# Attention b: the values are weighed in one 512-column accumulation, a step later, and the projections around it move

## The edit

The values of step `s - 1` are weighed in one accumulation of 12 matmuls of 512 columns at the beginning of step `s`, behind the projection of q for step `s + 1`. The values of a batch are always projected in the pair's first step, behind k. The output projection of the pair before moves from the beginning of the pair's first step (or a pass's end) to behind the transposes of tiles 2 and 3 of that step. The turns of the two PSUM banks, and the programs of ScalarE, VectorE and GpSimd, follow. Splitting the output weights of a new pass moves to that pass's first step. At the end, one weighing and one output projection are left behind the loop.

```diff
@@ uses
             uses += [("q", s + 1)] if s + 1 < ALL else []
-            uses += [("o", p, b - 1, t) for t in range(TPB)] if h == 0 and b > 0 else []
             uses += [("k", s + 1)] if s + 1 < ALL else []
-            uses += [("v", p, b, i) for i in range(2)] if h == 0 and b > 0 else []
...
+            uses += [("v", p, b, i) for i in range(2)] if h == 0 and s > 0 else []
+            uses += [("o", *divmod(s // PAIR - 1, B), t) for t in range(TPB)] if h == 0 and s > 0 else []
+        uses += [("o", PASSES - 1, B - 1, t) for t in range(TPB)]
@@ TensorE, weigh_values
-                    toks = slice(half * TOK // 2, (half + 1) * TOK // 2)
-                    pe.wait_ge(s_t.sem, s_t.at(s, 2 * half + 1))
...
+                    pe.wait_ge(s_t.sem, s_t.at(s, TPB - 1))
+                    pe.wait_ge(s_pj.sem, s_pj.at("v", p, b, 1))
+                    pe.wait_ge(s_olo.sem, s_olo.at(s - 2))
...
                     terms = [y for j in range(TPB) for y in products([x[:, j, h * D:(h + 1) * D] for x in v2],
-                                                                     [x[:, j, toks] for x in pt])]
...
+                                                                     [x[:, j, :] for x in pt])]
+                    matmuls(pe, b_o[s % 2][:, :], terms).then_inc(s_pv.sem)
@@ TensorE, the loop over steps
                     if s + 1 < ALL:
                         project("q", s + 1)
-                    if h == 0 and b > 0:
-                        project_out(p, b - 1)
+                    if s > 0:
+                        weigh_values(s - 1)
                     turn_probs(s, 0)
                     turn_probs(s, 1)
                     scores(s, (2, 3))
                     if s + 1 < ALL:
                         project("k", s + 1)
-                    late = h == 0 and b > 0
-                    if late:
+                    if h == 0 and s > 0:
                         values(p, b)
-                    else:
-                        weigh_values(s, 0)
                     if ahead:
                         turn_ahead(s, 0)
                     turn_probs(s, 2)
                     turn_probs(s, 3)
                     if ahead:
                         turn_ahead(s, 1)
+                    if h == 0 and s > 0:
+                        project_out(*divmod(s // PAIR - 1, B))
                     if s + 1 < ALL:
                         scores(s + 1, (0, 1))
                     if ahead:
                         turn_ahead(s, 2)
-                    if late:
-                        weigh_values(s, 0)
-                    weigh_values(s, 1)
-                    if ahead:
                         turn_ahead(s, 3)
-                    if s % STEPS == STEPS - 1:
-                        if p + 1 < PASSES:
-                            values(p + 1, 0)
-                        project_out(p, B - 1)
+                weigh_values(ALL - 1)
+                project_out(PASSES - 1, B - 1)
@@ VectorE, the loop over steps (low parts, and the adds of the output projection)
                     if s + 1 < ALL:
                         project("q", s + 1)
-                    if h == 0 and b > 0:
-                        project_out(p, b - 1)
+                    if s > 0:
+                        weigh_values(s - 1)
...
                     if s % STEPS == STEPS - 2 and p + 1 < PASSES:
                         low(p + 1, 0)
                         low(p + 1, 1)
+                    if h == 0 and s > 0:
+                        project_out(*divmod(s // PAIR - 1, B))
                     if s + 1 < ALL:
                         maxima(s + 1, (0, 1))
                         normalise(s + 1, (0, 1))
...
-                    weigh_values(s)
```

More of the change, by code:

```diff
@@ L1353, in attention_b_phase @@
             uses += [("q", s + 1)] if s + 1 < ALL else []
-            uses += [("o", p, b - 1, t) for t in range(TPB)] if h == 0 and b > 0 else []
             uses += [("k", s + 1)] if s + 1 < ALL else []
-            uses += [("v", p, b, i) for i in range(2)] if h == 0 and b > 0 else []
-            if s % STEPS == STEPS - 1:
-                uses += [("v", p + 1, 0, i) for i in range(2)] if p + 1 < PASSES else []
-                uses += [("o", p, B - 1, t) for t in range(TPB)]
+            uses += [("v", p, b, i) for i in range(2)] if h == 0 and s > 0 else []
+            uses += [("o", *divmod(s // PAIR - 1, B), t) for t in range(TPB)] if h == 0 and s > 0 else []
+        uses += [("o", PASSES - 1, B - 1, t) for t in range(TPB)]
         turn = {u: i for i, u in enumerate(uses)}
@@ L1446, in _ @@
                         scale(1)
+                    if s % STEPS == 0 and p > 0:
+                        low(p, 3)
                     if s % STEPS == 0 and 0 < p < PASSES - 1:
@@ L1450, in _ @@
                         low(p + 1, 2)
-                    if s % STEPS == STEPS - 1 and p + 1 < PASSES:
-                        low(p + 1, 3)
             @block.tensor
@@ L1494, in turn_probs, with weigh_values @@
                     ins.then_inc(s_tp.sem)
-                def weigh_values(s, half):
+                def weigh_values(s):
                     p, b, h = of(s)
-                    toks = slice(half * TOK // 2, (half + 1) * TOK // 2)
-                    pe.wait_ge(s_t.sem, s_t.at(s, 2 * half + 1))
[L1500 to L1504, removed]
+                    pe.wait_ge(s_t.sem, s_t.at(s, TPB - 1))
+                    pe.wait_ge(s_pj.sem, s_pj.at("v", p, b, 1))
+                    pe.wait_ge(s_olo.sem, s_olo.at(s - 2))
+                    if p == 0 and h == 1 and b + 1 < B:
+                        pe.wait_ge(norm.s_lo.sem, norm.s_lo.at((b + 2) * TPB - 1))
                     terms = [y for j in range(TPB) for y in products([x[:, j, h * D:(h + 1) * D] for x in v2],
-                                                                     [x[:, j, toks] for x in pt])]
-                    ins = matmuls(pe, b_o[s % 2][:, toks], terms)
-                    if half == 1:
-                        ins.then_inc(s_pv.sem)
+                                                                     [x[:, j, :] for x in pt])]
+                    matmuls(pe, b_o[s % 2][:, :], terms).then_inc(s_pv.sem)
                 def project_out(p, b):
@@ L1661, in _ @@
                             high(p + 1, n)
+                    if s % STEPS == 0 and p > 0:
+                        high(p, 3)
                     if s + 1 < ALL:
@@ L1665, in _ @@
                         turn_ahead(s, 2)
-                    weigh_values(s)
-                    if ahead:
                         turn_ahead(s, 3)
-                    if s % STEPS == STEPS - 1 and p + 1 < PASSES:
-                        values(p + 1, 0)
-                        high(p + 1, 3)
+                weigh_values(ALL - 1)
             @block.vector
```

## What the kernel has to compute

```python
def _L0_attn_b_ref(x, wq_codes, wq_scales, bq, ...):
    B, S, D = x.shape
    q = _mxfp4_matmul(x, wq_codes, wq_scales) + bq
    k = _mxfp4_matmul(x, wk_codes, wk_scales) + bk
    v = _mxfp4_matmul(x, wv_codes, wv_scales) + bv
...
    scores = jnp.einsum('bqhd,bkhd->bhqk', q, k) / jnp.sqrt(jnp.float32(HEAD_DIM))
    attn = jax.nn.softmax(scores, axis=-1)
    out = jnp.einsum('bhqk,bkhd->bqhd', attn, v).reshape(B, S, NUM_HEADS * HEAD_DIM)
    return _mxfp4_matmul(out, wo_codes, wo_scales) + bo
```

## Where the time went without the edit

| | us |
|---|---|
| time, median of 3 runs (3059.44 to 3060.11) | 3060.08 |
| profiled execution, its own time | 3060.52 |
| its span | 3058.7 |
| TensorE (PE) busy in the span | 2787.2 |
| VectorE (DVE) busy | 1858.3 |
| ScalarE (ACT) busy | 1395.5 |
| GpSimd (POOL) busy | 709.3 |

### One profiled run, no edit

One profiled execution on the slowest core, in us unless ns is written; L12 is line 12 of the kernel. 1 busy time (PEld: TensorE's weight loads), 2 busy tenths in 40 slices (PEclk: granted clock), 3 DMA queues, 4 the chain that ended last, 5 costly groups with the idle time before them and its releaser, 6 DMA issues. The chain is left out here.

```text
span 3058.7 us, 44701 instructions
## 1 busy us (share of the span) xinstructions
PE 2787.2 (91%) x15405; PEld 2362.1 (77%) x15405; DVE 1858.3 (61%) x3808; ACT 1395.5 (46%) x3377; POOL 709.3 (23%) x660
## 2 busy tenths in 40 slices
PE   6789799889988994999688999999999999998999
PEld 5677687777777873788477888888888888886887
DVE  5676666666666675443356766666666666665432
ACT  4556556556555565323234444444444444443321
POOL 2445455545545550000111201010101010000000
PEclk8999999999999996899888999999999999999999
DMA  4113211211222203200201302020202010003000
GB/s 167 57 63 110 70 63 66 80 63 63 83 70 69 70 1 114 114 1 1 66 1 21 77 8 49 8 49 8 49 8 49 8 49 8 1 1 114 15 17 25
DMA packets 73007, 149.46 MB, mean 49 GB/s; under 512 B 6304, under 2 KB 39632, under 8 KB 72528
## 3 DMA queue, kind: packets, MB, share of 16 engines
q1 hardware_dynamic: 72784, 146.59, 15.2%
HBM read 125.33 MB, written 21.23 MB: 48 GB/s over the span
## 5 line engine op out<-in xcount | busy, mean ns | idle before, releaser
L1607 ACT ACTIVATE ab_prob<-psum,ab_ng 128x512 f32<-128x512 f32 x256 | 176.7, 690 | 220.4 <-DVE ab_ng L1701 217.3
L1613 ACT ACTIVATE ab_pt_hi<-psum 128x512 fp32r<-128x512 f32 x256 | 139.9, 597 | 186.5 <-PE psum L1493 186.2
L84 PE MATMUL psum<-ab_xt_hi,ab_w_hi 128*128 128x512 f32 x512 | 205.6, 402 | 13.3 <-issue 5.3
L1428 POOL TENSOR_TENSOR ab_w_lo<-ab_w_raw,ab_w_hi 128x1024 fp32r<-128x1024 f32 x16 | 40.2, 2512 | 736.0 <-ACT ab_w_hi L1583 736.0
L84 PE MATMUL psum<-aa_wq_hi,aa_xs 128*128 128x512 f32 x512 | 199.6, 436 | 6.1 <-DVE aa_wq_lo L1116 4.9
L84 PE MATMUL psum<-ab_xt_hi,ab_w_lo 128*128 128x512 f32 x512 | 204.2, 399 | 0.0
L84 PE MATMUL psum<-ab_xt_lo,ab_w_hi 128*128 128x512 f32 x512 | 203.0, 396 | 0.0
L1424 POOL TENSOR_TENSOR ab_w_raw<-ab_w_raw,ab_w_sc 128x1024 f32<-128x1024 f32 x32 | 76.7, 2398 | 519.0 <-DMA ab_w_sc<-in_wq_scales 348.3
L1715 DVE TENSOR_TENSOR ab_pt_lo<-psum,ab_pt_hi 128x512 fp32r<-128x512 f32 x256 | 164.6, 684 | 48.6 <-ACT ab_pt_hi L1613 48.5
L1030 ACT ACTIVATE aa_prob<-psum,aa_mx 128x128 f32<-128x128 f32 (+3 forms) x256 | 133.0, 525 | 130.0 <-DVE aa_mx L1191 129.6
L708 POOL TENSOR_SCALAR aa_prob<-aa_prob,aa_ri 128x128 f32<-128x128 f32 (+3 forms) x256 | 144.0, 575 | 184.5 <-DVE aa_ri L1197 184.5
(11 more groups left out here) (249 smaller groups left out, 8725.7 us busy)
## 6 DMA issues: line engine op xcount, KB each, us to landing
aa_xs<-xt_dram SPq DMA_DIRECT2D x112, 512.0 KB, 3.7
w_dram<-wt_a SPq DMA_DIRECT2D x1, 8448.0 KB, 23.4
xt_dram<-aa_xs SPq DMA_DIRECT2D x16, 512.0 KB, 2.9
wt_b<-w_dram SPq DMA_DIRECT2D x9, 768.0 KB, 10.3
qz_raw<-in_w SPq DMA_DIRECT2D x2, 2816.0 KB, 18.7
aa_stage<-in_Wo SPq DMA_DIRECT2D x16, 256.0 KB, 2.7
ab_w_raw<-in_wq_codes SPq DMA_DIRECT2D x8, 512.0 KB, 3.6
ab_w_sc<-in_wq_scales SPq DMA_DIRECT2D x32, 128.0 KB, 6.0
```

Source lines behind the costliest of these rows:

```text
L84: ins = pe.matmul(out, lhs, rhs, start=fresh and n == 0, stop=n == len(terms) - 1, skip_group_check=True)
L1428: po.tensor_tensor(w2[1][:, n, :], w_raw[:, n, :], f32(w2[0][:, n, :]), ALU.subtract).then_inc(s_wlo_vo.sem)
L1607: ac.activation(prob[:, t % 2, :], b_sc[t % 2][:, :], ACT.Exp, bias=ng[:, t:t + 1], scale=SCALE, accum_out=rs[:, t:t + 1]).then_inc(s_exp.sem)
L1613: ac.activation(pt[0][:, :, t * P:(t + 1) * P], b_t[t % 2][:, :].rearrange("p (j t) -> p j t", j=TPB), ACT.Copy).then_inc(s_thi.sem)
```

## Forecast, written ahead of the run

The prediction took TensorE to set the time, busy 99.08 of 100 us at full clock. Its terms, −7 − 18 + 30 + 17 + 5 = +27 us, gave 3087 us, range 3050 to 3106.

## On the chip

Run time went up by 1.1%.

| | before | after |
|---|---|---|
| time, us (median of 4 runs each) | 3060.1 (3059.44 to 3061.14) | 3093.53 (3091.88 to 3094.95) |
| span of the profiled execution, us | 3058.7 | 3091.6 |
| PE busy, us (instructions) | 2787.2 (15405) | 2793.0 (14637) |
| DVE busy, us | 1858.3 | 1876.7 |

The ratio is 1.0109 (95% interval 1.0091 to 1.0126): slower by 33.4 us. TensorE starts 768 matmuls fewer, and the kernel still takes longer.

What follows compares the result with a forecast made beforehand.

Steps and rivals of the forecast that it cites:

- The merged accumulation saves 0.1 us a step, 7 us in all: Weighing the values: 24 half-width matmuls take 2.84 us, 12 full-width ones 2.77; 7 us saved in 64 steps.
- The wait before the second half of the weighing goes away, 18 us: Weighing's second half often came 0.58 us after the matmul before; about 0.45 us saved in some 40 steps, 18 us.
- The second head's step waits 0.95 us for k's low part, 30 us: Pair's second head: weighing no longer hides the softmax, so TensorE waits for k; 0.95 us in 32 pairs, 30 us lost.
- The splitting at a pass's end makes the third projection tile wait 2.4 us, 17 us: VectorE's 2.36 us of weight splitting precedes the adds freeing two PSUM banks; about 2.4 us wait, seven times, 17 us lost.
- The first pass's normalisation ahead loses some of its cover, 5 us: In the first pass, the normalisation ahead was to lose some of its cover: 5 us lost.
- The rival: VectorE ends the chain a microsecond sooner, banks free in time; only savings stay, 3035 to 3040 us; chance of faster 0.18.

## Afterwards

### Why the prediction was right

The forecast was 3087 us, slower by 27; the change made it 3093.5, slower by 33.4. The main cause of the outcome: the change saves about 1 us of TensorE's time in each of 32 pairs, but takes away the matmuls that hid the softmax in the second head's step, which costs about as much again, so that a pair in the middle of a pass takes 37.94 us against 38.03. What is left is the loss of the irregular steps. The change puts 2.4 us of weight splitting in front of the adds that free the output projection's PSUM banks, which costs about 24 us at seven pass ends (29.8 us once and 26.4 to 27.9 us six times, where such steps take 24.2). The first pass, in which three steps also prepare the next batch's input, and the end together take 14 us more. With half of the weighing put back behind k the kernel took 3058.9 us, with the splitting moved into VectorE's idle time 3068.5, with the weighing of those three steps put back into them 3074.4, and with all three moves 3027.2.

The mechanism was forecast. That the total came within 6.4 us is in part luck, since errors of single terms cancelled: by estimate from the lengths measured, the savings came to some 35 us where 25 were forecast (a pair is 0.98 us shorter than before where half of the weighing is put back, and lacks 0.1 us of the width there, 32 times), and the pass ends, the first pass and the end lost some 38 us where 22 were forecast.

- *The merged accumulation saves 0.1 us a step, 7 us in all.* Right: with the accumulation cut back into halves at the new place the kernel took 7.0 us more. The rows of the forecast, 2.84 and 2.77 us, give 0.07 us a step and 4.5 us in all; that the rounded figure was met is luck.
- *The wait before the second half of the weighing goes away, 18 us.* It went, but the saving is larger. The pair fell from 38.03 to 37.05 us where half of the weighing was put back, 31 us over 32 pairs, of which some 4 are the width of the other half: about 27 us of waits. The forecast missed a second wait, of 0.22 us, in front of the output projection's second tile. It stood in 21 pairs of the kernel before and is gone too; with the slower start behind it that is 0.38 us each, 8 us.
- *The second head's step waits 0.95 us for k's low part, 30 us.* Right. The chain from the first transposes to k's low part kept its 6.7 us, and the scores come 0.9 us later than the matmuls in front of them would let them. Half of the weighing put back took 0.9 us off each pair behind the first pass, with the price of its narrow matmuls in it. The 34.7 us that it gave in all hold other things too: 5.1 us at the end, and in its profiled execution 3 us of fewer spells at the lower clock.
- *The splitting at a pass's end makes the third projection tile wait 2.4 us, 17 us.* The mechanism was right, the size too small: 25.0 us came back when the splitting was moved. Matmuls started 2.37 us apart there, as forecast. In three of six later pass ends the clock then fell and cost another 1.5 us, and at the first pass's end the splitting took 4.51 us and not 2.36, beside a GpSimd multiplication of 2.67 us, with the lower clock behind it too.
- *The first pass's normalisation ahead loses some of its cover, 5 us.* Too small: its steps take 8.0 us more, although 2.8 us of weighing moved out of the stretch measured, so about 10.8. The transposes of the fourth tile of the next batch's input waited 3.1 to 3.2 us, three times, where they had waited at most 1.7. Weighing there again gave 13.8 us in these steps, more than the change had taken.
- *Not in the sum: the end.* The last step has no projection to cover its chain, and the first half of the weighing, which had covered a part of it, moved behind it. From q of step 63 to the last output projection 43.89 us pass in place of 37.83; 2.8 us of the 6.1 are weighing that moved into this stretch. The rest is a wait of 2.8 us for the probabilities in place of 0.6, and then 12 matmuls that start 0.43 us apart and not 0.23, less the savings.

The rival, in which VectorE is no longer behind when a step starts, so that the chain shortens and only the savings stay (3035 to 3040 us), did not occur. The low part of the weighed values stands where q's stood, and the chain kept its length. What that rival took for granted can be had by other means: with all three moves the same kernel took 3027.2 us, 1.1% under the kernel before.

### What to carry to other kernels

When an engine is busy 99% of the time, ask of each block of its work what it hides before moving it: a block that stands between two links of a chain on other engines can hide up to its own length of that chain, and no longer does once it is moved away; here 1.4 us of matmuls put back between them gave 0.9 us a pair. Count the saving and the lost cover per step, then look separately at the steps that differ (pass ends, look-ahead, the last one); here the regular steps came out about even and the irregular ones made the loss. In front of an operation that frees a buffer, put no work that could as well be done in an earlier idle gap of the same engine.

### What had not been expected of the hardware

A short idle time can cost more than itself. At the end of the third pass TensorE started no matmul for 2.37 us; these are windows of the changed kernel from just before, just after and a little later (length, busy time of PE, PEld, DVE, ACT, POOL with their instructions, granted clock, DMA share, GB/s), and one behind the same idle time a pass earlier:

```profile
2019.00:2021.40 2.40, 2.40 (x11) 1.65 (x9) 2.36 (x4) 2.40 (x4) 0.00 (x0) 1.00 0.00 0
2023.40:2026.90 3.50, 3.46 (x8) 2.75 (x9) 1.12 (x2) 0.00 (x0) 1.56 (x1) 0.51 0.77 186
2027.00:2030.00 3.00, 3.00 (x15) 2.42 (x14) 1.90 (x4) 0.33 (x1) 0.00 (x0) 1.00 0.60 81
1868.30:1872.00 3.70, 3.65 (x16) 2.99 (x17) 1.81 (x3) 0.00 (x0) 1.58 (x1) 1.00 0.82 188
```

The granted clock is half (1.2 GHz) for 3.5 us and then whole again (2.4 GHz); eight matmuls start in that time, where sixteen start in 3.7 us at the full clock. Of six idle times of the same length in the changed kernel three were followed by it, and one of six in the kernel with half of the weighing put back; why these, no run here tells.

VectorE waits for GpSimd. In the timeline of the changed kernel a normalisation, 0.49 us elsewhere, takes 2.62 us when it starts 0.07 us after a GpSimd multiplication has started:

```profile
1779.71 2.40 POOL L1422 TENSOR_TENSOR ab_w_raw<-ab_w_raw,ab_w_sc 128x1024 f32<-128x1024 f32 x1 [8.22 <-DMA ab_w_sc<-in_wv_scales]
1779.78 2.62 DVE L1696 TENSOR_SCALAR ab_prob<-ab_prob,ab_ri 128x512 f32<-128x512 f32 x1
...
1782.50 0.49 DVE L1696 TENSOR_SCALAR ab_prob<-ab_prob,ab_ri 128x512 f32<-128x512 f32 x1
```

It ends 0.3 us after GpSimd's operation, and k's low part and a wait of TensorE of 0.59 us follow from it. In five of the six passes between the first and the last of the changed kernel one first head's step meets GpSimd in this way and takes 25.0 to 25.3 us; in the sixth that step does not, and takes 24.2. The Trainium skill, in "SBUF — State Buffer", section "Who interferes with whom", says that VectorE and GpSimd share one pair of SBUF ports, that of two operations which need it the one that issues first holds it for its whole length, and that the other "fully blocks"; it names tensor_scalar, which this normalisation is, among those that can need it. This trace agrees, with 2.62 against 0.49 us. No run here took GpSimd's work away. Over the whole kernel these normalisations came to 139.4 us before and 154.9 us after: 9 of 256 took over 0.8 us before and 20 after, each of them beside an operation of GpSimd.
